# Setup of a graph network kernel: edge records of 3 to 5 chunks in float16 between other work, gathers for 128 partitions

**Profile.** How to read it: one execution, slowest core, us unless ns; L and a number is a source line. 1 busy time by engine, 2 the same in 40 slices (tenths; PEclk the granted TensorE clock), 3 DMA queues, 4 the chain that set the end, 5 groups by cost and what they waited for, 6 DMA issues and landing times.

```text
span 1172.6 us, 25349 instructions
## 1 busy us (share of the span) xinstructions
PE 1045.7 (89%) x10553; PEld 640.1 (55%) x10553; DVE 534.5 (46%) x1036; ACT 288.3 (25%) x590; POOL 69.4 (6%) x69
## 2 busy tenths in 40 slices
PE   0245788889879999999999999999999999999997
PEld 0234677777655565555546555475544755447455
DVE  4397699999452335632222213232231313544333
ACT  0246688888561000000000000000000001212100
POOL 3811000000000000000000000000000000000000
PEclk9855799999989999999999999999999999999999
DMA  5404566777789586587766987669865798745941
GB/s 187 106 13 110 215 280 284 290 327 309 293 328 377 198 327 238 228 324 294 274 227 235 371 344 257 226 251 373 343 254 209 275 378 315 266 169 202 411 154 31
DMA packets 60761, 301.78 MB, mean 257 GB/s; under 512 B 12026, under 2 KB 15210, under 8 KB 57125
## 3 DMA queue, kind: packets, MB, share of 16 engines
q1 hardware_dynamic: 49768, 290.54, 64.6%
q0 software_dynamic: 8416, 9.50, 3.0%
q10 hardware_dynamic: 2522, 0.98, 0.4%
HBM read 235.69 MB, written 65.26 MB: 257 GB/s over the span
## 4 chain that ended last, share of the span: by engine, by line
PE 78%; DMA 9%; DVE 5%; issue 3%; ACT 3%; ACTq 2%; DVEq 0%; SPq 0%
PE ps L1253 45%; PE ps L1246 17%; DMA weight_mats<-arena 8%; PE ps L1208 4%; PE ps L1364 3%; PE ps L1339 3%; PE ps L1163 2%; PE ps L1221 2%; ACTq L956 1%; DVE arena L676 1%; DMA edge_table<-arena 1%; ACT arena L1012 1%; ACTq L959 1%; ACT x_buf L1067 1%; PE ps L1190 0%
## 5 line engine op out<-in xcount | busy, mean ns | idle before, releaser
L1253 PE MATMUL ps<-arena,parts_even 125*128 125x500 f32 (+2 forms) x700 | 267.5, 537 | 0.0
L1253 PE MATMUL ps<-arena 125*128 125x500 f32 (+2 forms) x700 | 267.5, 537 | 0.0
L1253 PEld LDWEIGHTS ps<-arena,parts_even 125*128 125x128 f32 x700 | 129.4, 188 | 120.6 <-issue 106.7
L1253 PEld LDWEIGHTS ps<-arena 125*128 125x128 f32 x700 | 129.3, 188 | 120.5 <-issue 106.7
L996 ACT ACTIVATE XT<-ps 128x500 f32<-128x500 f32 (+2 forms) x49 | 26.5, 540 | 492.3 <-PE ps L1221 492.3
L1246 PE MATMUL ps<-arena 125*128 125x500 f16 (+3 forms) x700 | 140.6, 354 | 1.7 <-DVE arena L708 1.3
L1364 PE MATMUL ps<-arena 64*128 64x52 f16 (+1 forms) x6500 | 106.7, 181 | 38.9 <-DVE arena L676 23.6
L1010 ACT ACTIVATE arena<-ps 128x400 f16<-128x400 f32 (+1 forms) x195 | 125.0, 641 | 42.4 <-PE ps L1364 36.1
L1364 PEld LDWEIGHTS ps<-arena 64*128 64x128 f16 x6500 | 96.7, 96 | 56.8 <-ACT arena L1012 31.7
L1012 ACT ACTIVATE arena<-ps 128x400 f32<-128x400 f32 (+1 forms) x195 | 117.7, 604 | 0.0
L671 DVE TENSOR_TENSOR arena<-arena 128x4224 f16<-128x4224 f16 (+2 forms) x52 | 116.2, 2235 | 0.0
(11 more groups left out here) (184 smaller groups left out, 721.1 us busy)
## 6 DMA issues: line engine op xcount, KB each, us to landing
arena<-weight_mats SPq DMA_DIRECT2D x20, 3250.0 KB, 11.9
arena<-weight_mats SPq DMA_DIRECT2D x20, 3000.0 KB, 11.9
arena<-count_mats SPq DMA_DIRECT2D x15, 3125.0 KB, 14.3
weight_mats<-arena SPq DMA_DIRECT2D x13, 3125.0 KB, 14.6
count_mats<-arena SPq DMA_DIRECT2D x13, 1562.5 KB, 6.2
arena<-weight_mats SPq DMA_DIRECT2D x4, 2437.5 KB, 8.9
arena<-weight_mats SPq DMA_DIRECT2D x4, 2250.0 KB, 8.5
arena<-count_mats SPq DMA_DIRECT2D x3, 2343.8 KB, 8.6
```

The source lines that it names most:

```text
L1253: ins = t.matmul(o, xs[:, k, :], rhs, start=(k == 0), stop=(k == NC - 1))
```

**Old kernel.**

| what | us |
|---|---|
| three runs: lowest, median, highest | 1166.4, 1170.55, 1171.84 |
| the profiled execution's own time, and its span | 1174.38, 1172.6 |
| DVE busy, 0 to 35, 35 to 62, 62 to 90 us of the span | 14.61, 12.96, 24.64 |
| PE busy over the whole span | 1045.7 (89%) |
| granted TensorE clock 62 to 90, 90 to 125, 125 to 300 us | 0.62, 0.50, 0.95 |

**Reference program.**

```python
x = _layernorm(x + L0(x))   # h = x + segment_sum(x[src], dst); relu(h @ W1 + b1) @ W2 + b2 + x @ Wres + bres
x = _layernorm(x + L1(x))   # two rounds: h + segment_sum(h[src], dst) / max(deg, 1), two linear maps, relu
x = _layernorm(x + L2(x))   # four rounds: x + 0.1 * tanh(x @ (W - W.T - 0.1 I).T + neigh + bias),
                            #   neigh weighted by dinv[src] * dinv[dst] * edge_weight, deg = sum of weights + 1
x = _layernorm(x + L3(x))   # relu(segment_sum((x @ W + b)[src] + edge_attr @ We + be, dst))
```

**Change tried.** Six groups of 3, 3, 5, 5, 5 and 4 chunks take the place of five groups of 5; each group's records are worked out behind the gathers that it needs, and other setup work of DVE is put between the groups. Records are kept in float16 and PE moves them with float16 products against an identity. The sums over slots that give the degrees are taken group by group, some copies go from DVE to ACT, and the flag's weight bound is taken from the table. The search stretch, the gathers and the bias rows cover 128 partitions where 125 did; x is loaded as 112 and 13 rows, and three bias columns are loaded by SP's queue. The first pair's one-hots are issued ahead of DVE's loop and wait for fewer columns.

```diff
+REC_AT = (0, 3, 6, 11, 16, 21, NC)
+RECS = len(REC_AT) - 1
 KCH = 5
...
-        dval = sb("dval", [NP, FINDS * FIND])
+        dval = sb("dval", [128, FINDS * FIND])
...
-        brow = sb("brow", [NP, 5, D])
+        brow = sb("brow", [128, 5, D])
...
-        win_i = at(20000, NP, [WIN], I32)
-        win = at(26000, NP, [WIN + FINDS * FIND])
-        found = at(32000, NP, [FINDS, FIND], U32)
+        win_i = at(20000, 128, [WIN], I32)
+        win = at(26000, 128, [WIN + FINDS * FIND])
+        found = at(32000, 128, [FINDS, FIND], U32)
...
-        sdw = at(51200, NP, [NC, SLOTS, 3])
+        sdw = at(54000, 128, [NC, SLOTS, 3])
-        rec = [at(75000 + 6656 * i, NP, [NC + 1, SLOTS]) for i in range(5)]
+        rec = [at(40000 + 3328 * i, NP, [NC + 1, SLOTS], F16) for i in range(4)]
...
+        def record_bank(b, n):
+
+            return ps[:, b % 4, 0:n * NP] if b < 12 else ps[:, 6, (b - 12) * NP:(b - 12 + n) * NP]
+
...
-            sp.dma_start(Xn[:, :, :], x.rearrange("(p c) f -> p c f", c=NC)).then_inc(x_in, 16)
+            rows = x.rearrange("(p c) f -> p c f", c=NC)
+            for a, z in ((0, 112), (112, NP)):
+                sp.dma_start(Xn[a:z, :, :], rows[a:z]).then_inc(x_in, 16)
+            for i, k in enumerate(("L0_b1", "L1_b1a", "L1_b2a")):
+                sp.dma_start(bcol[:, i:i + 1], ...).then_inc(w_in, 16)
...
-                                             bass.IndirectOffsetOnAxis(ptr3[:, c:c + 1], 1)).then_inc(sd_in[c // CG], 16)
+                                             bass.IndirectOffsetOnAxis(ptr3[:, c:c + 1], 1)).then_inc(sd_in[recs_to(c + 1) - 1], 16)
...
-            for i in range(NC // CG):
-                cs = slice(CG * i, CG * i + CG)
-                dve.wait_ge(sd_in[i], 16 * CG)
-                source, weight = sdw[:, cs, 0:last, 0], sdw[:, cs, :, 2]
-                hi, lo, w1, w2 = (r_[:, cs, 0:last] for r_ in rec[:4])
-                cnt = cntR[:, cs, :]
-                v.tensor_tensor(cnt, sdw[:, cs, :, 1], d_c[:, cs].to_broadcast([NP, CG, SLOTS]), ALU.is_equal)
-                link(v.tensor_scalar(hi, source, 1.0 / NC, -0.5 + 0.5 / NC, ALU.mult, ALU.add))
-
-                wm = w_slots[:, cs, :]
+
+            def records(i):
+
+                cs, n = slice(REC_AT[i], REC_AT[i + 1]), REC_AT[i + 1] - REC_AT[i]
+                dve.wait_ge(sd_in[i], 16 * n)
+                source, weight = sdw[0:NP, cs, 0:last, 0], sdw[0:NP, cs, :, 2]
+                hi, lo, w1, w2 = (r_[:, cs, 0:last] for r_ in rec)
+                cnt, wm = cntR[:, cs, :], w_slots[:, cs, :]
+                v.tensor_tensor(cnt, sdw[0:NP, cs, :, 1], d_c[:, cs].to_broadcast([NP, n, SLOTS]), ALU.is_equal)
+                link(v.tensor_scalar(hi32[:, 0:n, :], source, 1.0 / NC, -0.5 + 0.5 / NC, ALU.mult, ALU.add))
                 v.tensor_tensor(wm, weight, cnt, ALU.mult)
-                link(v.tensor_scalar(hi, hi, ROUND_MAGIC, -ROUND_MAGIC, ALU.add, ALU.add))
-
-                v.tensor_copy(w1h[:, cs, :], wm)
-                link(v.scalar_tensor_tensor(lo, hi, -float(NC), source, ALU.mult, ALU.add))
-                v.tensor_reduce(w_max[:, i:i + 1], wm.rearrange("p c s -> p (c s)"), AX, ALU.max, apply_absolute_value=True)
-                v.tensor_tensor(w2, wm[:, :, 0:last], w1h[:, cs, 0:last], ALU.subtract)
-                v.scalar_tensor_tensor(lo, lo, 1.0, cnt[:, :, 0:last], ALU.add, ALU.mult)
-                v.tensor_copy(w1, w1h[:, cs, 0:last]).then_inc(rec_ok, 1)
-            dve.wait_ge(rec_ok, NC // CG)
-
-            v.tensor_reduce(flags[0:NP, 1:2], cntR[:, 0:NC, last], AX, ALU.max)
-            link(v.tensor_reduce(flags[0:NP, 2:3], w_max, AX, ALU.max))
-            link(v.tensor_scalar(flags[0:NP, 2:3], flags[0:NP, 2:3], WEIGHT_MAX, None, ALU.is_gt))
+                link(v.tensor_scalar(hi, hi32[:, 0:n, :], ROUND_MAGIC, -ROUND_MAGIC, ALU.add, ALU.add))
+                v.tensor_copy(w1, wm[:, :, 0:last])
+                link(v.scalar_tensor_tensor(lo32[:, 0:n, :], hi, -float(NC), source, ALU.mult, ALU.add))
+                v.tensor_reduce(S8[:, cs, 0], cnt, AX, ALU.add)
+                v.scalar_tensor_tensor(lo, lo32[:, 0:n, :], 1.0, cnt[:, :, 0:last], ALU.add, ALU.mult)
+                v.tensor_tensor(w2, wm[:, :, 0:last], w1, ALU.subtract).then_inc(rec_ok, 1)
+                link(v.tensor_reduce(S8[:, cs, 1], wm, AX, ALU.add))
+
+            records(0)
+            records(1)
+
+            dve.wait_ge(x_in, 32)
+            link(v.tensor_reduce(flags[0:NP, 4:5], Xn[:, :, :].rearrange("p c f -> p (c f)"), AX, ALU.max,
+                                 apply_absolute_value=True))
+            v.tensor_scalar(flags[0:NP, 4:5], flags[0:NP, 4:5], X_MAX, None, ALU.is_gt)
+            records(2)
+            dve.wait_ge(round_ok, 1)
+            v.scalar_tensor_tensor(parts_even[:, 1], Xn[:, :, :], X_SCALE, parts_even[:, 0], ALU.mult,
+                                   ALU.subtract).then_inc(parts0_ok, 1)
+            records(3)
+
+            dve.wait_ge(w_in, 16 * 21)
+            v.tensor_tensor(W8[0:1, :], W8[0:1, :], be_row[:, :], ALU.add).then_inc(w8_in, 1)
+            for i, k in enumerate(("L1_W1a", "L1_W1b", "L1_W2a", "L1_W2b")):
+                v.tensor_reduce(l1_max[:, i:i + 1], raw_w[:, RAW.index(k), :], AX, ALU.max, apply_absolute_value=True)
+            v.tensor_reduce(l1_max[:, 4:5], bcol[:, 1:3], AX, ALU.max, apply_absolute_value=True)
+            link(v.tensor_reduce(l1_max[0:1, 5:6], brow[0:1, 2, :], AX, ALU.max, apply_absolute_value=True))
+            v.tensor_tensor(Wn["L0_Wres"][:, :], Wn["L0_Wres"][:, :], ident[:, :], ALU.add)
+            v.tensor_tensor(brow[:, 0, :], brow[:, 0, :], brow[:, 1, :], ALU.add)
+            link(v.tensor_reduce(flags[:, 3:4], l1_max, AX, ALU.max))
+            v.tensor_scalar(flags[:, 3:4], flags[:, 3:4], L1_MAX, None, ALU.is_gt)
+            dve.wait_ge(wt_ps, len(WT))
+            dve.wait_ge(wt_copied, 3)
+            k = list(WT).index("L2_W")
+            link(v.tensor_tensor(WT["L2_W"][:, :], ps[:, 4, k * D:k * D + D], raw_w[:, RAW.index("L2_W"), :], ALU.subtract))
+            v.scalar_tensor_tensor(WT["L2_W"][:, :], ident[:, :], -GAMMA, WT["L2_W"][:, :], ALU.mult, ALU.add)
+
+            records(4)
+            dve.wait_ge(fold_ps, 1)
+            dve.wait_ge(fold_copied, 1)
+            v.tensor_tensor(brow[0:NP, 2:4, :], brow[0:NP, 2:4, :],
+                            ps[0:NP, 5, 2 * D:4 * D].rearrange("p (i f) -> p i f", f=D), ALU.add).then_inc(wt_ok, 1)
+            dve.wait_ge(w8_ps, 1)
+            v.tensor_copy(W8_rep[:, :], ps[:, SUM_BANK, 0:D]).then_inc(w8_ok, 1)
+            records(5)
+            link(v.tensor_reduce(flags[0:NP, 1:2], cntR[:, 0:NC, last], AX, ALU.max))
             v.tensor_reduce(flags[:, 0:1], flags[:, :], AX, ALU.max).then_inc(flag_ok, 1)
-
-
-            v.tensor_reduce(S8[:, :, 0], cntR[:, 0:NC, :], AX, ALU.add)
...
             def fast():
                 dve.wait_ge(iotas, 1)
+                dve.wait_ge(col_ok, 4)
+                for u in range(STEPS):
+                    produce(0, u)
                 dve.wait_ge(col_ok, 16)
-                dve.wait_ge(w8_ps, 1)
-                link(v.tensor_copy(W8_rep[:, :], ps[:, SUM_BANK, 0:D]))
-                dve.sem_inc(w8_ok, 1)
-                with dve.Fori(0, PAIRS) as q:
+                with dve.Fori(1, PAIRS) as q:
...
+            for b in range(4):
+                record_columns(b)
+            for i, k in enumerate(WT):
+                if k != "L2_W":
+                    act.wait_ge(wt_ps, len(WT))
+                    s.activation(WT[k][:, :], ps[:, 4, i * D:i * D + D], ACT.Copy).then_inc(wt_copied, 1)
+            for b in range(4, 8):
+                record_columns(b)
+            act.wait_ge(fold_ps, 1)
+            s.activation(L1_W[0][:, :], ps[:, 5, 0:D], ACT.Copy)
+            s.activation(L1_W[1][:, :], ps[:, 5, D:2 * D], ACT.Copy).then_inc(fold_copied, 1)
+            for b in range(8, 16):
+                record_columns(b)
...
+            def record_rows(b):
+
+                g, k = divmod(b, 4)
+                if k == 0:
+                    pe.wait_ge(rec_ok, recs_to(min(8 * g + 8, NC)))
+                if 4 <= b < 12:
+                    pe.wait_ge(col_ok, b - 3)
+                n = min(4, PAIRS - 4 * g)
+                for j in range(n):
+                    q = 4 * g + j
+                    ins = t.matmul(record_bank(b, n)[:, j * NP:j * NP + NP],
+                                   rec[k][:, 2 * q:2 * q + 2, :].rearrange("p c s -> p (c s)"), ident16[0:NP, 0:NP],
+                                   start=True, stop=True)
+                ins.then_inc(col_ps, 1)
+
+            pe.wait_ge(ident_ok, 1)
+            for b in range(4):
+                record_rows(b)
             pe.wait_ge(w_in, 16 * 21)
             for i, k in enumerate(WT):
                 t.transpose(ps[:, 4, i * D:i * D + D], raw_w[:, RAW.index(k), :], ident[:, :]).then_inc(wt_ps, 1)
```

(135 more changed lines are left out.)

**Estimate beforehand.** The prediction took the serial setup, limited by the last gather (end near 61.5 us), as the bound: landing, last records and tail put the first one-hot at 73, so 1170.5 - 17 = 1153.5, predicted as 1154 us, between 1147 and 1161.

**After the run.** Run time went down by 1.8%.

The changed kernel takes 1149.28 us (median, 1149.01 to 1150.13), the kernel before 1170.43 us in the same comparison: a ratio of 0.9824, 95% interval 0.9805 to 0.9842. That is 21.15 us faster. The profiled span fell from 1172.6 to 1147.2 us.

The account below looks back on a forecast made before the run.

Parts of the forecast that it names:

- the setup's loss comes off the end almost one for one: Whole kernel: everything behind the first one-hot hangs on it, so 17 us lost in the setup shorten the time by 17.
- The 13 pairs and the rounds: Stages behind the setup: they keep their code, so no gain or loss of their own was forecast.
- the low clock of the first pairs: First pairs behind the setup: their low clock should only move with them.
- The tail from DVE's last record to the first one-hot: End of the setup: slot sums go from this stretch, so about 4.5 us remain of 8.1.
- The last four chunks' records: Setup, behind the last gather's landing: at 0.83 us a chunk, with their sums about 4 us, until 68.5.
- how much earlier the first one-hot comes: End of the setup: first one-hot at 73 us where it was 90.14, 17 us earlier.
- the last gather as the limit: Setup: the last gather ends near 61.5 us and lands about 3 us later; the last records and tail follow.
- the gathers' end: Setup: start 3.5 us earlier, 25 gathers taking 40.8 us, 2 us added; the last ends near 61.5 us.
- the prediction's own later terms: Setup behind the last gather: landing about 3 us, last four chunks' records about 4 us, tail about 4.5 us.
- the start of the gathers: Setup, first gather at 22.13 us before: transfers spread over all DMA engines let it start 3.5 us earlier.
- The 2 us added for gathers held by DVE's two-source operations: Setup gathers: records between them make DVE's long two-source operations more frequent, which holds gathers; 2 us added.
- the way to a slower kernel: Setup: nearly each of 20 gathers held by 1.5 us, first one-hot past 100 us, time 1181; slower 0.02.

**Why the prediction was right in direction and range, and too small in size.**

The main cause of the measured gain: VectorE (DVE) waits far less in the setup. The setup ends with the first one-hot, the first operation of the stage behind it. Up to there DVE is busy for 52.20 us before and 51.08 after, but idle for 37.9 us before and 14.2 after, and the first one-hot starts at 65.24 us, not at 90.14. Both parts of the change do this, and the larger share comes from the spread: the search stretch, the gathers and the bias rows for 128 partitions, x as 112 and 13 rows.

| kernel | first one-hot, us | earlier than before by | median faster than before by | ratio (95% interval) |
|---|---|---|---|---|
| new order, no spread | 79.61 | 10.53 | 9.68 | 0.9915 (0.9887 to 0.9944) |
| new order, spread of x alone | 74.18 | 15.96 | 16.17 | 0.9869 (0.9833 to 0.9906) |
| old order, spread | 73.89 | 16.25 | 17.73 | 0.9838 (0.9814 to 0.9861) |
| new order, spread of all but x | 69.27 | 20.87 | 21.99 | 0.9823 (0.9792 to 0.9854) |
| the whole change | 65.24 | 24.90 | 21.15 | 0.9824 (0.9805 to 0.9842) |
| the whole change, without DVE's reduction over x | 61.29 | 28.85 | 28.30 | 0.9750 (0.9724 to 0.9776) |

The first one-hot is read from one profiled execution of each kernel; each median is set against that of the kernel before in the same comparison.

At the first one-hot the parts, 16.25 and 10.53 us, add to a little more than the 24.90 of both. In time, the spread alone can't be told from the whole change. That the order adds to it is shown by the first one-hot (73.89 and 65.24 us), not by the times.

- The step that the setup's loss comes off the end almost one for one held. In five of the six kernels the median moved as the first one-hot did, to within 1.5 us. The whole change is the exception: its median moved by 21.15 us, 3.75 less, though in its profiled execution the first product behind the pairs came 26.9 us earlier and the span fell by 25.4 (that execution of before was itself 4 us over its median). The kernel before took 1170.43 us in that comparison and 1171.98 and 1172.37 in the others, which covers at most 1.9 us of the gap; the rest stays open. The 13 pairs and the rounds took about what they had (227.13 and 854.83 us, before 229.09 and 853.37), and the low clock of the first pairs moved with them, as the prediction had it: 0.50 from 65 to 95 us, before from 90 to 125.
- The tail from DVE's last record to the first one-hot was put at 4.5 us, where it had been 8.1. It measured 4.48, from 60.76 to 65.24. The last four chunks' records were put at 4 us and took 3.6.
- Mis-sized: how much earlier the first one-hot comes. The prediction said 17 us, the traces 24.90. It took the last gather as the limit: end at 61.5, landing 3 us later, then the last records and the tail. The term that was off is the gathers' end, by 11.7 us: they ended at 49.77. The first started at 14.51, not near 18.6: the search stretch landed after 4.5 us and not 12.0, the pointers from it were ready at 13.6, and the store of the edge table, which the gather then waited for, landed after 5.3 us and not 9.3. The gathers went 1.25 us apart, not 1.52, as GpSimd needed 0.95 us for one of 128 rows and 1.21 for one of 125.
- And the limit was another. Records ended at 60.76, well behind the last gather, because DVE had 34.6 us of work in one stretch from the first group's records at 26.20; it never waited for a later group. With the measured end of the gathers the prediction's own later terms would have put the first one-hot at 61.3, 4 us too early. With DVE's reduction over x left out (3.49 us) the gathers ended 0.2 us earlier and the first one-hot came 3.95 us earlier. With x loaded in one piece the last gather ended 4.0 us earlier and the first one-hot came 4.0 us later.
- So the time in the range owes something to luck. One for one, the 24.90 us would have given 1145.6 us, just below the range of 1147 to 1161; the median moved by 21.15. And of the two errors in the first one-hot, the gathers put 11.7 us too late and DVE's own work left out (4 us), one took from the other.
- The prediction counted the spread only at the start of the gathers. It put that start 3.5 us earlier; it came 7.6 earlier. The spread also carries x: with everything on 125 partitions x was in at 40.1 us, after the whole change at 25.3. About half of that is the earlier issue (11.8 us, not 19.3), as SP's queue issues x behind the search stretch. The first group of gathers, issued from 22.38, was not usable before 40.36 with everything on 125 partitions. x in one piece doesn't do that by itself: with the rest spread, x was in at 35.3 and the first group was used from 27.86.
- The 2 us added for gathers held by DVE's two-source operations were about right in kind: one took 4.01 us beside DVE's long two-source operation over x, a few others 1.1 to 1.3 where 0.95 is usual. In that trace it cost nothing, since DVE waited for no gather behind the first group. That nearly every gather would be held by 1.5 us, the way to a slower kernel, did not happen.

From 13 to 18 us of the kernel before, with the table's store and the search stretch on their way and no engine at work, 0.29 of the 16 DMA engines were busy (0.31 with the order alone); 5 of 16 would be 0.31. The Trainium skill, in "DMA: Bandwidth & Descriptors", section "Why a DMA increments its semaphore by 16 and not by 1", says that a transfer runs on the largest number of engines up to 16 that divides its slowest dimension on both sides, which for 125 is 5. The traces agree with it as far as this share shows. The store, of 128 rows in every run, landed after 9.1 to 9.3 us where the search stretch had 125 rows, and after 5.3 to 5.6 where it had 128.

**What to carry to other kernels.**

Read a window in which only transfers run by the DMA share. Here 0.29 with two transfers in flight was the sign of a narrow one, and what its spread gave was more than its own 7.5 us: the store beside it, x, which is issued behind it, and the gathers all came earlier. When work is moved under transfers, add up the work of the engine that uses them, from its first input on, before taking the last transfer as the limit: here the start of the first record plus 39.0 to 39.7 us gave the start of the next stage in three kernels that shared the order. A small test tells which of the two limits holds: leave out one operation of that engine whose result nothing in the stretch needs, and see whether the end moves. And read such a change from the trace as well as from the time: 8.65 us at the first one-hot could not be told apart in the times of two kernels.

**What the runs showed of the hardware that was not expected.**

- An indirect gather of the edge table for 128 rows usually took GpSimd 0.95 us to issue, one for 125 rows 1.21 us, in every run with either.
- Issuing a small transfer took long while x was loaded in one piece of 125 rows. Two bias columns of 0.5 KB took 5.30 and 5.35 us to issue on ACT's queue before, and with the order alone two bias rows of 62.5 KB took 5.64 and 6.43. In the changed kernel the bias rows took 0.5 us each. With x alone back in one piece, a weight matrix of 64 KB took 8.44 us to issue and a bias row 4.37. ACT came to its first instruction, a table load, at 42.94 before, 3.3 us after PE started on x, and at 22.15 after, 3.2 us ahead of it.
- A gather that was issued while DVE ran its two-source operation of 3.49 us over x was held. After the change it took 4.01 us, started 0.3 us behind that operation; in the kernel before and in four other runs the one gather that started so took 3.16 to 3.91 us. With x loaded in one piece none started so, and none took over 1.0 us. Beside the one-source reduction of 3.48 us a gather took 0.95.

```profile
32.85 3.48 DVE L620 TENSOR_REDUCE flags<-x_buf 125x1 f32<-125x3200 f32 x1
33.68 0.95 POOL L491 DMA_INDIRECT arena<-edge_table,ptr  x1 [0.30 <-issue]
...
41.09 3.49 DVE L625 SCALAR_TENSOR_TENSOR parts_even<-x_buf,parts_even 125x3200 f16<-125x3200 f32 x1
```

The Trainium skill, in "SBUF — State Buffer", section "Who interferes with whom", says that a DVE instruction with two inputs from SBUF contends with a GpSimd instruction that reads SBUF, and one with a single input, outside the two-port modes, does not. The traces agree with it: the gather reads its pointers there.
